# Six pieces of the copy of x in flight instead of three, and the ranks of the tiles' first destinations fetched in the node phase

### Which function is being tuned?

```python
h = jnp.maximum(_layernorm(x), 0.0)
x = x + segment_sum(edge_weight[:, None] * h[dst], src, 50000)
h = jnp.maximum(_layernorm(x), 0.0)
x = x + gat(h)      # two GATv2 convolutions over the edges and a self loop for each node
```

### What was edited?

The number of semaphores, and so of pieces in flight, becomes a constant of 6; piece i waits for piece i - 6. The first scatter waits for all six semaphores. The four fetches of `at_first` and the four stores into `begin` leave the end of `weighted_scatter`. The fetches become the first instructions of GpSimd in `node_projections`, the stores come behind SyncE's last store of that phase.

```diff
+IN_FLIGHT = 6
 def copy_chunks(k, eng, first, count):
     for i in range(first, min(first + count, k["x1_copies"])):
         to, frm = k["x1_chunks"][i]
-        if i >= 3:
-            eng.wait_ge(k["x1_copied"][i % 3], 16 * (i // 3))
-        eng.dma_start(to, frm).then_inc(k["x1_copied"][i % 3], 16)
+        c = i % IN_FLIGHT
+        if i >= IN_FLIGHT:
+            eng.wait_ge(k["x1_copied"][c], 16 * (i // IN_FLIGHT))
+        eng.dma_start(to, frm).then_inc(k["x1_copied"][c], 16)
 # weighted_scatter, sync
-            sp.wait_ge(at_first_in, 16 * NC)
-            for c in range(NC):
-                n = min(P, T - c * P)
-                sp.dma_start(k["begin"][0:1, c * P:c * P + n], at_first[0:n, c:c + 1]).then_inc(begin_in, 16)
...
-            sp.wait_ge(begin_in, 16 * NC)
 # weighted_scatter, gpsimd
                 if t.static and t.n == 0:
                     for i, copied in enumerate(k["x1_copied"]):
-                        pool.wait_ge(copied, 16 * ((k["x1_copies"] - i + 2) // 3))
+                        pool.wait_ge(copied, 16 * ((k["x1_copies"] - i - 1) // IN_FLIGHT + 1))
...
             pipeline(pool, SETS, U, [(6, scatter), (1, gather)])
-            pool.wait_ge(values_out[1], 16 * NC)
-            for c in range(NC):
-                pool.indirect_dma_start(at_first[:, c:c + 1], None, rowv.rearrange("(v o) -> v o", o=1),
-                                        bass.IndirectOffsetOnAxis(k["first_dst_i"][:, c:c + 1], 0),
-                                        bounds_check=rowv.shape[0] - 1).then_inc(at_first_in, 16)
             pool.wait_ge(added, 16 * M * SETS)
-            pool.wait_ge(at_first_in, 16 * NC)
 # node_projections, sync
             pipeline(sp, R.tiles, UNROLL, [(0, R.first(load)), (19, R.final(store))], R.tiles - 1)
+            sp.wait_ge(at_first_in, 16 * NC)
+            for c in range(NC):
+                n = min(P, k["t"] - c * P)
+                sp.dma_start(k["begin"][0:1, c * P:c * P + n], at_first[0:n, c:c + 1]).then_inc(begin_in, 16)
             for q in range(U):
                 sp.wait_ge(stored[q], 16 * ((R.supers - q) // U + 1))
+            sp.wait_ge(begin_in, 16 * NC)
 # node_projections, gpsimd, before its pipeline
+            for c in range(NC):
+                pool.indirect_dma_start(at_first[:, c:c + 1], None, rowv.rearrange("(v o) -> v o", o=1),
+                                        bass.IndirectOffsetOnAxis(k["first_dst_i"][:, c:c + 1], 0),
+                                        bounds_check=rowv.shape[0] - 1).then_inc(at_first_in, 16)
-             "x1_copied": ph.sems("x1_copied", 3),
+             "x1_copied": ph.sems("x1_copied", IN_FLIGHT),
```

More of the change, by code:

```diff
@@ L665, in weighted_scatter @@
         place_t = [ph.sb(f"place_t{q}", [P, NC, P], I32) for q in range(2)]
-        last_f, at_first = ph.sb("last_f", [P, R.tiles]), ph.sb("at_first", [P, NC], I32)
+        last_f = ph.sb("last_f", [P, R.tiles])
         dfirst, dlast = ph.sb("dfirst", [P, 512]), ph.sb("dlast", [k["h1"], 514])
@@ L670, in weighted_scatter @@
         bank = [chain_ps, count_ps]
-        zeros, cleared, at_first_in = ph.sb("zeros", [P, pads[0].shape[1]]), ph.sem("cleared"), ph.sem("at_first_in")
+        zeros, cleared = ph.sb("zeros", [P, pads[0].shape[1]]), ph.sem("cleared")
         ends_in, values_out, values_in = ph.sem("ends_in"), ph.sems("values_out", 2), ph.sems("values_in", 2)
-        begin_in = ph.sem("begin_in")
         gathered, added = ph.sems("gathered", U), ph.sem("added")
@@ L1036, in tail_count, with node_projections @@
     return 16 * (J * full + (1 if R.supers % U == q else 0))
-def node_projections(nc, k, x1, w_parts, xl, xe):
+def node_projections(nc, k, x1, w_parts, xl, xe, rowv):
     R = k["rows"]
@@ L1077, in node_projections @@
         s = {n: ph.sem(n) for n in names}
+        at_first, at_first_in, begin_in = ph.sb("at_first", [P, NC], I32), ph.sem("at_first_in"), ph.sem("begin_in")
         block = ctx.enter_context(nc.Block())
@@ L2134, in gnn @@
             early.close()
-            node_projections(nc, k, x1, w1, xl1, xr1)
+            node_projections(nc, k, x1, w1, xl1, xr1, rowv)
         edge_softmax(nc, k, "ed1", xl1, xr1, oute1, flags_d, ranks_d, k["a1"], H)
```

### What does the profiler show before the change?

One profiled execution on the slowest core, in us unless ns is written; L12 is line 12 of the kernel. 1 busy time (PEld: TensorE's weight loads), 2 busy tenths in 40 slices (PEclk: granted clock), 3 DMA queues, 4 the chain that ended last, 5 costly groups with the idle time before them and its releaser, 6 DMA issues. The chain is left out here.

```text
span 6358.3 us, 125894 instructions
## 1 busy us (share of the span) xinstructions
PE 4633.6 (73%) x25998; PEld 3875.2 (61%) x25998; DVE 5009.2 (79%) x20948; ACT 3841.6 (60%) x10322; POOL 3874.0 (61%) x3946
## 2 busy tenths in 40 slices
PE   1356565666999999978888859999999978881000
PEld 1244444445999999944444449999999955551000
DVE  3366666665888888889999959998999989994666
ACT  0122222224777777779999958888888854442333
POOL 1488888884333333344444448888888877775776
PEclk9677777778999999999999979999999999995555
DMA  7644444445666666589999955655555569997998
GB/s 235 178 81 81 81 81 81 81 81 121 215 222 217 212 220 221 207 304 352 352 348 348 336 185 198 203 184 195 178 190 174 178 206 290 292 288 254 326 314 278
DMA packets 689202, 1365.06 MB, mean 215 GB/s; under 512 B 104740, under 2 KB 315133, under 8 KB 688872
## 3 DMA queue, kind: packets, MB, share of 16 engines
q1 hardware_dynamic: 450456, 809.03, 39.0%
q0 software_dynamic: 226656, 500.50, 27.9%
q10 hardware_dynamic: 11824, 52.96, 2.2%
HBM read 862.14 MB, written 623.75 MB: 234 GB/s over the span
## 5 line engine op out<-in xcount | busy, mean ns | idle before, releaser
L1356 POOL DMA_INDIRECT ed_gl<-xl,ed_idx x784 | 834.0, 1064 | 625.7 <-ACT ed_v L1383 414.6
L1953 PE MATMUL np_op<-w_part,np_hTa 128*128 128x258 f32 x6256 | 1041.2, 288 | 43.9 <-DVE np_lr L1858 43.7
L1532 PE MATMUL ed_spread<-ed_xe,ed_pick 128*128 128x258 f32 x2352 | 738.1, 424 | 264.8 <-DVE ed_pick L1411 188.2
L1953 PEld LDWEIGHTS np_op<-w_part,np_hTa 128*128 128x128 f32 x6256 | 861.7, 190 | 69.7 <-issue 69.2
L1027 POOL DMA_INDIRECT xr<-np_lr,np_at x391 | 383.4, 980 | 804.1 <-ACT np_lr L1201 782.3
L1532 PEld LDWEIGHTS ed_spread<-ed_xe,ed_pick 128*128 128x128 f32 x2352 | 400.9, 196 | 680.4 <-DVE ed_pick L1411 466.8
L1239 PE MATMUL np_lp<-w_part,np_hTa 128*128 128x344 f32 x3128 | 771.9, 329 | 0.0
L952 POOL DMA_INDIRECT x<-l_sums,l_sidx x392 | 617.7, 1576 | 218.3 <-issue 187.7
L1367 ACT ACTIVATE ed_ab<-ed_g 128x512 f32<-128x512 f32 (+1 forms) x784 | 410.4, 524 | 376.6 <-DVE ed_g L1419 362.5
L1429 DVE CUSTOM_DVE_ANT_0 ed_ab<-ed_ab,kept_a,ed_g 128x128 f32<-128x128 f32 (+1 forms) x1960 | 635.9, 362 | 0.0
L719 ACT ACTIVATE l_sd<-l_mv,kept_eps 128x4 f32<-128x4 f32 x98 | 29.2, 298 | 1002.7 <-DVE l_mv L871 1002.7
(11 more groups left out here) (286 smaller groups left out, 13006.7 us busy)
## 6 DMA issues: line engine op xcount, KB each, us to landing
oute<-ed_out SPq DMA_DIRECT2D x49, 2080.0 KB
ed_xe<-xr SPq DMA_DIRECT2D x392, 258.0 KB
xl<-np_lr SPq DMA_DIRECT2D x65, 1548.0 KB
np_l<-xl SPq DMA_DIRECT2D x65, 1536.0 KB
ed_xe<-xr SPq DMA_DIRECT2D x392, 129.0 KB
oute<-ed_out SPq DMA_DIRECT2D x49, 1032.0 KB
xl<-np_lr SPq DMA_DIRECT2D x65, 774.0 KB
x<-in_x_dram SPq DMA_DIRECT2D x125, 400.0 KB, 4.5
```

The costliest lines, as they stand in the source:

```text
L1356: pool.indirect_dma_start(gl[t.slot % U][:].rearrange("p b w -> p (b w)"), None, xl, bass.IndirectOffsetOnAxis(idx[S.q][:, S.j:S.j + 1], 0 ...
L1532: ins = nc.tensor.matmul(spread[t.slot % 2][:, b, 0:WB], pick[t.slot % 3][:], xe_rows[c % 3][:, t.slot % 4, b, :], start=True, stop=True)
L1953: ins = nc.tensor.matmul(op[q][:, i, 0:G + 2], h[:, c * P:(c + 1) * P], w_parts[part][:, c, i, :], start=(n == 0), stop=(n == 3 * KC - 1))
```

### How fast was the old version?

| What | Before |
|---|---|
| Time, median of 3 runs | 6363.96 us (6355.83 to 6369.61) |
| Profiled execution | 6360.01 us |
| Its span | 6358.3 us |
| Granted TensorE clock, mean | 0.882 |
| Busy share PE / DVE / ACT / POOL | 73% / 79% / 60% / 61% |
| Piece of the copy (400 KB), issue to landing, median of 125 | 4.5 us |
| Slices 1 to 3 of 40 (159 us each), DMA throughput | 235, 178, 81 GB/s |

### Faster or slower?

About level: a run takes 0.45% less time than it did.

| What | Before | After |
|---|---|---|
| Time, median of 5 runs each | 6359.25 us | 6332.92 us (6329.0 to 6335.82) |
| Ratio, 95% interval | | 0.9955 (0.9941 to 0.9968) |
| Span of the profiled execution | 6358.3 us | 6327.3 us |
| Piece of the copy, issue to landing, median | 4.5 us | 7.5 us |

The account below looks back on a forecast made before the run. The prediction had the whole program stand behind two waits, GpSimd's for the copy of x and the phase's end behind the ranks' fetches and stores: 6364 - 18 - 8 = 6338 us, between 6321 and 6353.

Parts of the forecast that it names:

- the two terms behind it: Whole program: an earlier end of the copy of x, about 18 us, and the ranks' fetches and stores moved, 8 us.
- The step that sized the copy too small: Copy of x: six pieces bring the lone copy to about 318 GB/s, about 10 us plus 8 us, together about 18.
- the wait's term: GpSimd's wait before its first scatter: the 86 us shrink by 318/282, about 10 us.
- The step that sized the ranks too large: End of the first layer's phase: four fetches and the four stores behind them leave the path, 8 us off.
- The four fetches cost the node phase's start nothing: Node phase's start: the fetches fit into GpSimd's 18.23 us of idleness before its first scatter, at no cost.
- The way to a slower kernel: First phases: small loads queue behind six pieces, some 4 us in each of three phases; about 6377 us, chance of slower 0.02.

### Why was the prediction right in its sum, and where its terms were off?

The forecast was 6338 us, 26 us under the 6364 us of before; the kernel took 6332.92 us, 26.3 us under the 6359.25 us that before took in five runs. The sign and the sum held. Of the two terms behind it, by the traces, one was too small and one too large, and that the sum came out within 0.3 us is luck: the two errors offset each other, and the measured gain has an interval of 20 to 38 us.

**The main cause: the copy of x ends earlier, because three pieces in flight left the DMA engines idle between pieces.** With the copy alone changed the kernel took 6332.63 us, as much as with both parts. In the stretch where the copy runs alone, the engines' busy share went from 0.87 to 0.99 and the throughput from 282 to 326 GB/s. Three pieces of 400 KB that land 4.5 us after issue make 273 GB/s (3 x 409.6 kB / 4.5 us), six that land after 7.5 us make 328 GB/s, twelve that land after 14.8 us make 332 GB/s. At 326 GB/s a piece occupies the engines for 1.26 us: three of them for 3.8 us of their 4.5, six for the whole 7.5. With twelve in flight the lone copy stayed at 325 GB/s and the kernel at 6333.62 us, so six reach what the engines give to this copy.

The Trainium skill, in "DMA: Bandwidth & Descriptors", section "Anatomy of one DMA — SWDGE (gpsimd) path", puts most of the fixed cost of a DMA that GpSimd issues into the wait for the write's receipt, before which the semaphore can't fire. In the trace of this copy, which SyncE issues, three pieces leave 0.7 us of their 4.5 us without data, and three more pieces fill them; what these 0.7 us consist of, no run here shows.

**The step that sized the copy too small.** The prediction took 10 us off the 86 us in which GpSimd waits for the copy, by a lone copy at 318 GB/s, and 8 us off the 150 us before that wait, 18 us in all. Measured: the first scatter, which needs the whole copy, started at 215.51 us instead of 237.97, 22.5 us earlier. The wait was 18.3 us shorter, against 10 in the prediction, and the gathers ahead of it were over 4.1 us earlier, against 8: it is the wait's term that was too small. The faster rate acts from the start of the phase in which the copy is finished, at about 107 us, and what it wins before GpSimd waits shortens the wait as well: from the two rates of the lone copy, an estimate for the 131 us from there to the first scatter of before is 131 us x (1 - 282/326) = 17.7 us. It agrees with the run that had six pieces in flight only from that phase on: its first scatter started 18.8 us earlier than before, and the kernel took 6333.53 us. So the phases ahead gave about 3.7 us in the traces, which the times don't resolve. With six pieces throughout they let the first gather start 5.8 us earlier (121.58 us instead of 127.35), but up to six pieces instead of three are then still to land.

How much too small is not sharp. With three pieces in flight the first scatter started at 237.97, 241.53 and 245.27 us in three traces, and the 22.5 us are counted from the earliest; with six or twelve it started at 214.29 to 219.22 us in four. Even the nearest two of these are 18.8 us apart. The times with the copy alone changed say 26 us, with an interval of 15 to 33 us, which does not exclude 18.

**The step that sized the ranks too large.** The prediction took 8 us off the phase's end for the four fetches of the tiles' ranks and the four stores behind them, and set the landing of the last scatter 4.9 us after the end of its issue. In the four kernels in which no fetch follows, GpSimd's wait for it was over 2.7 to 4.2 us after that end, so there was more to win than the prediction saw. The traces of before and after show 5.4 us nevertheless: from the last scatter's issue to VectorE's first work of the next phase it took 20.87 us before and 15.44 us after. What it overlooked is the drain: an instruction at the phase's end that took GpSimd 5.61 us before and 5.28 us after. It starts when GpSimd's own last wait is over, and the barrier waits for it. The fetches delayed it, the stores ran in its shadow: with the stores alone moved, SyncE was done 4.8 us before the drain began, and the stretch was still 20.42 us. Without the fetches the drain began 4.3 us after the last scatter's issue began, instead of 9.4 us, and stayed on the path itself.

**What the times can't show.** With the ranks alone moved the kernel took 6356.92 us against 6358.88 us, a ratio of 0.9996 (0.9986 to 1.0005). The stretch at the phase's end is 14.9 to 16.5 us in all four kernels that move the fetches, and 20.3 to 20.9 us in the three that leave them (before, the copy alone changed, the stores alone moved). But the node phase that takes the work over lasted 1210.0 us with the whole change and 1211.0 to 1211.1 us in the other three that move the fetches, against 1209.8 us before and 1209.3 us with the copy alone changed. So up to 1 or 2 us may be paid back there, and the rest is under what a time of 6360 us resolves. The stores at least run in the shadow of a drain at their new place too: with the whole change SyncE is done at 2689.2 us, and GpSimd's drain lasts from 2688.6 us for 7.01 us. That the ranks' 5 us reach the end was not shown.

**What held.** The four fetches cost the node phase's start nothing: its first scatter came 17.4 us after GpSimd's first instruction there, and 18.4 us before. The way to a slower kernel, small loads of the first phases queued behind six pieces instead of three, did not come about: the wait of the edge check for its loads ended at 30.62 us instead of 30.52, and the phases ahead were over sooner, as the first gather started at 121.58 us instead of 125.68.

### What carries over to other kernels?

Where one engine waits for a long copy, read the DMA share of a stretch in which the copy runs alone. Here 0.87 left room for deeper issue, and 0.99 left none. Pieces in flight x bytes / landing time is the throughput: here doubling from three to six raised it from 273 to 328 GB/s, and from six to twelve only doubled the landing time. Apply the faster rate to the whole stretch over which the copy runs, not only to the wait that it ends. At the end of a phase ask which engine reaches the barrier last, its drain included: work that overlaps another engine's drain, as the stores did here, gains nothing by being moved.

### What did the runs show of the hardware that was not expected?

In this kernel GpSimd's drain at the end of a phase is longer where the phase issued indirect DMAs. Of the kernel before, the closing lines of `constants`, `weighted_scatter`, `node_projections` and the two `edge_softmax` phases:

```profile
L179 POOLq DRAIN  x1: 46/46/46, 9.2 to 9.2; - x1
...
L1051 POOLq DRAIN  x1: 7007/7007/7007, 2715.9 to 2715.9; - x1
L1265 POOLq DRAIN  x2: 7705/8828/9950, 3632.6 to 5712.2; - x2
```

The first phase has no indirect DMA and drains in 0.05 us; `weighted_scatter` takes 5.61 us (above), the node phase 7.01 us, the edge phases 7.7 and 9.95 us. In the other phases that gather by indirect DMA it is 0.71, 2.67 and 4.33 us; the last is 3.87 us in the kernel after, whose code there is the same. At the end of `weighted_scatter` it is 5.607 us in each of the three traces with the fetches there and 5.281 us in each of the four without them. What sets the length was not tried.

In the kernel after, copy and gathers together had the DMA engines move 364 GB/s over 30 us, at a share of 0.98, against 326 GB/s at 0.99 for the lone copy. So a share near 1 does not stand for one throughput, and the 318 GB/s that copy and gathers had moved together before, which the prediction took as the mark for the lone copy, was no bound on either.
